# Attention units written out in a row, and a selective scan with its decay in PSUM and one place for the spread rows of B and C

**Profile.** How to read it: one execution, slowest core, us unless ns; L and a number is a source line. 1 busy time by engine, 2 the same in 40 slices (tenths; PEclk the granted TensorE clock), 3 DMA queues, 4 the chain that set the end, 5 groups by cost and what they waited for, 6 DMA issues and landing times. The chain is left out here.

```text
span 6555.7 us, 130442 instructions
## 1 busy us (share of the span) xinstructions
PE 5790.3 (88%) x40132; PEld 1876.3 (29%) x40132; DVE 5401.3 (82%) x8884; ACT 4376.6 (67%) x5001; POOL 1370.4 (21%) x1612
## 2 busy tenths in 40 slices
PE   4699985999999999999965676499999999999996
PEld 4122221333323332333212222123333333333331
DVE  4788966888888888888957999688888888888885
ACT  2477762777777777777754444177777777777774
POOL 0122211212211221122113444122212221222110
PEclk8799996999999999999977888699999999999998
DMA  3344314344334433443310000243344433443341
GB/s 124 63 71 71 58 30 74 70 86 88 68 72 88 88 67 73 88 87 62 68 35 10 0 0 0 54 82 70 73 85 87 79 69 81 88 88 63 78 77 47
DMA packets 260708, 436.39 MB, mean 67 GB/s; under 512 B 80304, under 2 KB 101936, under 8 KB 259120
## 3 DMA queue, kind: packets, MB, share of 16 engines
q1 hardware_dynamic: 260144, 428.70, 33.2%
HBM read 168.96 MB, written 47.86 MB: 33 GB/s over the span
## 5 line engine op out<-in xcount | busy, mean ns | idle before, releaser
L847 DVE TENSOR_REDUCE ffn_half_max<-banks 128x1 f32<-128x512 f32 x6144 | 3800.1, 681 | 638.6 <-PE banks L600 602.9
L721 ACT ACTIVATE ffn_probs<-banks 128x1024 f32<-128x1024 f32 x3072 | 2984.6, 1021 | 766.9 <-PE banks L617 745.1
L617 PE MATMUL banks<-ffn_q_stack,ffn_k_stack 64*128 64x512 bf16 (+1 forms) x12288 | 2466.7, 379 | 64.0 <-ACT ffn_probs L721 38.6
L600 PE MATMUL banks<-ffn_k_stack,ffn_q_stack 64*128 64x512 bf16 x6144 | 2164.4, 385 | 77.8 <-DMA ffn_q_stack<-ffn_q_parts 56.4
L627 PE MATMUL banks<-ffn_probs,ffn_v 128*32 128x512 f32 x12288 | 1636.5, 605 | 0.0
L617 PEld LDWEIGHTS banks<-ffn_q_stack,ffn_k_stack 64*128 64x128 bf16 (+1 forms) x12288 | 772.1, 94 | 1520.5 <-ACT ffn_probs L721 1021.9
L600 PEld LDWEIGHTS banks<-ffn_k_stack,ffn_q_stack 64*128 64x128 bf16 x6144 | 574.4, 94 | 921.5 <-DVE ffn_half_max L847 667.9
L847 DVE TENSOR_REDUCE first_half_max<-banks 128x1 f32<-128x512 f32 x1024 | 634.5, 682 | 105.1 <-PE banks L600 102.8
L824 POOL CAST ffn_max_parts<-ffn_negmax 128x16 bf16<-128x16 f32 x192 | 37.9, 198 | 2837.2 <-DVE ffn_negmax L852 1968.5
L721 ACT ACTIVATE first_probs<-banks 128x1024 f32<-128x1024 f32 x512 | 498.8, 1021 | 171.2 <-PE banks L617 168.5
L1373 PE MATMUL banks<-scan_hc,ident 128*128 128x512 f32 x512 | 306.8, 730 | 169.2 <-POOL scan_hc L1474 168.3
(11 more groups left out here) (223 smaller groups left out, 3783.2 us busy)
## 6 DMA issues: line engine op xcount, KB each, us to landing
ffn_k_stack<-ffn_k_parts SPq DMA_DIRECT2D x576, 128.0 KB
ffn_q_stack<-ffn_q_parts SPq DMA_DIRECT2D x576, 128.0 KB, 9.2
ffn_xk<-node_values SPq DMA_DIRECT2D x48, 512.0 KB, 4.1
ffn_xq<-node_values SPq DMA_DIRECT2D x48, 512.0 KB, 5.3
ffn_xv<-node_values SPq DMA_DIRECT2D x48, 512.0 KB, 6.4
ffn_oT<-ffn_ctx_sb SPq DMA_DIRECT2D x768, 32.0 KB, 2.0
ffn_xr<-node_values SPq DMA_DIRECT2D x48, 512.0 KB, 4.0
ffn_rspread<-reciprocals SPq DMA_DIRECT2D x192, 128.0 KB
```

The source lines that it names most:

```text
L600: nc.tensor.matmul(a_bank(key), qs[pa][rows, 4 * b + pair, qb * P:(qb + 1) * P], ks[pa][rows, 4 * b + pair, half * HALF:(half + 1) * HALF] ...
L617: return nc.tensor.matmul(out[:, b, :], ks[p][rows, at, kb * P:(kb + 1) * P], qs[p][rows, at, (g % 2) * HALF:(g % 2 + 1) * HALF], start=ma ...
L721: nc.scalar.activation(probs[:, at:at + 2, :], b_banks(key), ACT.Exp).then_inc(s.b_taken, 1)
L847: nc.vector.tensor_reduce(half_max[:, g % 2, r % 2, (r % 8) // 2, b, r // 8:r // 8 + 1], a_bank(key), AX.X, ALU.max, negate=True).then_inc ...
```

**Starting point.**

| what | value |
|---|---|
| device time, median of 3 runs (lowest to highest) | 6554.88 us (6554.55 to 6556.29) |
| profiled execution: its own time, its span | 6557.48 us, 6555.7 us |
| busy share of the span: TensorE, VectorE, ScalarE, GpSimd | 88%, 82%, 67%, 21% |
| row maxima in the long attentions, VectorE, x6144 | 3800.1 us |
| exponentials in the long attentions, ScalarE, x3072 | 2984.6 us |
| the scan's recurrence, VectorE, x128 | 433.6 us, 3387 ns each; median 3420 ns, shortest 2291 ns |
| the scan's product of B and u, VectorE, in the rows of one batch | 1.19 to 1.22 us each |
| the scan's product with C, GpSimd, x128 | 300.0 us, 2344 ns each |
| the scan's sums over states, TensorE, x512 | 306.8 us, 730 ns each |
| queues of instructions (two), bytes | 6.14 MB and 1.55 MB |
| mean granted TensorE clock | 0.941 |

**Computes.**

```python
x = x + attn_a(layernorm(x))      # 16 heads of 8, q and k normalised
x = x + ffn(layernorm(x))         # 6 nodes, each an 8-head attention over 1024 positions
x = x + attn_b(layernorm(x))      # a selective scan, below
x = x + ffn(layernorm(x))         # the same 6 nodes again

# attn_b: depthwise convolution of u, then for every channel d and state n (32 states)
def step(h, xt):
    d_t, b_t, c_t, u_t = xt
    h = h * jnp.exp(d_t[:, :, None] * A_T[None]) + b_t[:, None, :] * u_t[:, :, None]
    y = jnp.einsum('bdn,bn->bd', h, c_t)
    return (h, y)
out = (y + u * D_param) @ W_out.T
```

**Modification.** In attention, the loops of all five engines become Python loops: all units are written out in a row, and every semaphore count and address is a constant. In the scan, the decay moves from SBUF to PSUM, into the four banks that held the rows of B. The rows of B and of C of a state go by turns through one pair of banks. The product with C gets a third buffer, the adding up of a state is split into halves with the next rows of B in between, and the decay is made two states ahead.

```diff
-            with loop(nc, pe, 0, units // 2 - 1) as i:
+            for i in range(units // 2 - 1):
                 u = 2 * i + 1
                 pe_unit(pe, u, 1, "middle")
                 pe_unit(pe, u + 1, 0, "middle")
...
-        decay = [ph.sb(f"decay{k}", [P, S]) for k in range(2)]
-        hc = [ph.sb(f"hc{k}", [P, S]) for k in range(2)]
+        hc = [ph.sb(f"hc{k}", [P, S]) for k in range(3)]
-        b_bank, c_bank, y_bank = (0, 6), 2, 4
+        bc_bank, y_bank = 2, 4
+        decay = [banks[:, k:k + 2, :].rearrange("p a n -> p (a n)") for k in (0, 6)]
...
-                    def accumulate(n):
+                    def accumulate(n, half):
...
+                        return nc.tensor.matmul(banks[:, y_bank + half, :], ident[:, :],
+                                                hc[n % 3][:, half * HALF:(half + 1) * HALF],
+                                                start=(n == 0), stop=(n == N - 1))
+
+                    def spread_rows(n, parts):
                         for half in range(2):
+                            mm = nc.tensor.matmul(banks[:, bc_bank + half, :], spread[:, n, :],
+                                                  scan[parts][0:96, bass.ds(b * S + half * HALF, HALF)],
+                                                  start=True, stop=True)
+                        return mm
+
+                    wait(pe, c_out, b * N)
+                    spread_rows(0, "b_parts").then_inc(b_spread, 1)
                     for n in range(N):
-                        wait(pe, bu_ready, b * N + n - 1)
...
-                        mm.then_inc(b_spread, 1)
-                        wait(pe, c_out, b * N + n)
...
-                        mm.then_inc(c_spread, 1)
+                        pe.wait_ge(bu_ready, b * N + n + 1)
+                        spread_rows(n, "c_parts").then_inc(c_spread, 1)
                         if n >= 2:
-                            accumulate(n - 2)
...
+                            accumulate(n - 2, 0)
+                        if n < N - 1:
+                            pe.wait_ge(c_out, b * N + n + 1)
+                            spread_rows(n + 1, "b_parts").then_inc(b_spread, 1)
+                        if n >= 2:
+                            accumulate(n - 2, 1).then_inc(y_added, 1)
...
+                    def decay_of(n):
+                        wait_apart(act, nega_ready, (h_ready, b * N + n - 1))
+                        nc.scalar.activation(decay[n % 2], scan["delta"][:, bass.ds(b * S, S)], ACT.Exp,
+                                             scale=nega[:, n:n + 1]).then_inc(decay_ready, 1)
+
+                    decay_of(0)
+                    decay_of(1)
                     for n in range(N):
-
-                        wait_apart(act, nega_ready, (h_ready, b * N + n - 1), (hc_ready, b * N + n - 1))
...
-                        act.wait_ge(c_spread, b * N + n + 1)
+                        wait_apart(act, nega_ready, (hc_ready, b * N + n - 1), (c_spread, b * N + n + 1))
                         nc.scalar.activation(c_sb[n % 2][:, :].rearrange("p (a n) -> p a n", a=2),
-                                             banks[:, c_bank:c_bank + 2, :], ACT.Copy).then_inc(c_out, 1)
+                                             banks[:, bc_bank:bc_bank + 2, :], ACT.Copy).then_inc(c_out, 1)
+                        if n < N - 2:
+                            decay_of(n + 2)
...
-                        nc.vector.tensor_tensor_scan(hs[n % 2][:, :], decay[n % 2][:, :], bu[n % 2][:, :], 0.0,
+                        nc.vector.tensor_tensor_scan(hs[n % 2][:, :], decay[n % 2], bu[n % 2][:, :], 0.0,
...
-                        wait(pool, y_added, b * N + n - 1)
-                        nc.gpsimd.tensor_tensor(hc[n % 2][:, :], hs[n % 2][:, :], c_sb[n % 2][:, :],
+                        wait(pool, y_added, b * N + max(n - 2, 0))
+                        nc.gpsimd.tensor_tensor(hc[n % 3][:, :], hs[n % 2][:, :], c_sb[n % 2][:, :],
```

More of the change, by code:

```diff
@@ L809, in _ @@
             act_unit(act, 0, 0, "first")
-            with loop(nc, act, 0, units // 2 - 1) as i:
+            for i in range(units // 2 - 1):
                 u = 2 * i + 1
@@ L891, in _ @@
             dve_unit(dve, 0, 0, "first")
-            with loop(nc, dve, 0, units // 2 - 1) as i:
+            for i in range(units // 2 - 1):
                 u = 2 * i + 1
@@ L955, in _ @@
             pool_unit(pool, 0, 0, "first")
-            with loop(nc, pool, 0, units // 2 - 1) as i:
+            for i in range(units // 2 - 1):
                 u = 2 * i + 1
@@ L1079, in _ @@
             sp_unit(sp, 0, 0, "first")
-            with loop(nc, sp, 0, units // 2 - 2) as i:
+            for i in range(units // 2 - 2):
                 u = 2 * i + 1
@@ L1366, in batch @@
                 def batch(b):
-                    def accumulate(n):
+                    def accumulate(n, half):
                         pe.wait_ge(hc_ready, b * N + n + 1)
-                        if n == 0:
+                        if n == 0 and half == 0:
                             wait(pe, mix_out, b)
+                        return nc.tensor.matmul(banks[:, y_bank + half, :], ident[:, :],
+                                                hc[n % 3][:, half * HALF:(half + 1) * HALF],
+                                                start=(n == 0), stop=(n == N - 1))
@@ L1372, in accumulate @@
+                    def spread_rows(n, parts):
                         for half in range(2):
[L1373 to L1376, removed]
-                    for n in range(N):
-                        wait(pe, bu_ready, b * N + n - 1)
[L1380 to L1383, removed]
-                        mm.then_inc(b_spread, 1)
-                        wait(pe, c_out, b * N + n)
[L1386 to L1389, removed]
-                        mm.then_inc(c_spread, 1)
-                        if n >= 2:
-                            accumulate(n - 2)
@@ L1393, in batch @@
-                    accumulate(N - 2)
-                    accumulate(N - 1)
+                            mm = nc.tensor.matmul(banks[:, bc_bank + half, :], spread[:, n, :],
[4 more added lines that the diff above has]
+                    spread_rows(0, "b_parts").then_inc(b_spread, 1)
@@ L1395, in batch @@
+                    for n in (N - 2, N - 1):
+                        accumulate(n, 0)
+                        accumulate(n, 1).then_inc(y_added, 1)
                     pe.wait_ge(y_ready, b + 1)
@@ L1410, in batch @@
                 def batch(b):
+                    def decay_of(n):
[4 more added lines that the diff above has]
+                    decay_of(1)
                     for n in range(N):
-                        wait_apart(act, nega_ready, (h_ready, b * N + n - 1), (hc_ready, b * N + n - 1))
-                        nc.scalar.activation(decay[n % 2][:, :], scan["delta"][:, bass.ds(b * S, S)], ACT.Exp,
-                                             scale=nega[:, n:n + 1]).then_inc(decay_ready, 1)
-                        act.wait_ge(c_spread, b * N + n + 1)
+                        wait_apart(act, nega_ready, (hc_ready, b * N + n - 1), (c_spread, b * N + n + 1))
                         nc.scalar.activation(c_sb[n % 2][:, :].rearrange("p (a n) -> p a n", a=2),
-                                             banks[:, c_bank:c_bank + 2, :], ACT.Copy).then_inc(c_out, 1)
+                                             banks[:, bc_bank:bc_bank + 2, :], ACT.Copy).then_inc(c_out, 1)
+                        if n < N - 2:
+                            decay_of(n + 2)
                 batch(0)
@@ L1444, in batch @@
                         nc.vector.tensor_tensor(bu[n % 2][:, :].rearrange("p (a n) -> p a n", a=2),
-                                                banks[:, b_bank[n % 2]:b_bank[n % 2] + 2, :],
+                                                banks[:, bc_bank:bc_bank + 2, :],
                                                 u_conv[:, :].rearrange("p (a n) -> p a n", a=2),
```

**Effect.** The kernel now needs 2.7% less time.

| | before | after |
|---|---|---|
| device time, median (lowest to highest) | 6554.72 us (6552.53 to 6556.29), 4 runs | 6377.2 us (6372.63 to 6384.65), 4 runs |
| profiled execution, span | 6555.7 us | 6373.4 us |
| instructions in the span | 130442 | 106906 |
| busy share: TensorE, VectorE, ScalarE, GpSimd | 88%, 82%, 67%, 21% | 90%, 83%, 69%, 21% |
| mean granted TensorE clock | 0.941 | 0.948 |

The ratio is 0.973 (95% interval 0.9714 to 0.9747): 177.5 us less by the medians. The stages do not overlap, so the two traces can be cut at the moments when ScalarE takes the keys that a unit prepares at its step 0. "First" and "last" are the first and last such marks of an attention.

What follows compares the result with a forecast made beforehand. The prediction took VectorE as the scan's bound before the change, then a 3.65 us ring per state, and jumps back as attention's cost. It summed 6555 - 115 - 54 = 6386 us, with 6345 to 6450 us in 8 of 10 cases.

Steps and rivals of the forecast that it cites:

- The recurrence frees itself from GpSimd: Scan: with its decay in PSUM, VectorE's recurrence keeps near 2.3 us beside GpSimd's product, instead of 3.42 us.
- A state at 3.65 us: Scan: one state takes 3.65 us instead of 4.57 us, 128 times, gaining 118 us.
- The ring through the single pair of banks: Scan: product 1.19, rows of C 0.59, copy 1.00, rows of B 0.6, four handovers of 0.05 to 0.1 us; about 3.65.
- Less a few at the batch starts: Scan: a few us taken off the 118 us gain for the batch starts, leaving 115 us in the sum.
- The way to the other side: Scan: TensorE's clock stays low, a state takes about 5.2 us, attention gains nothing; near 6640 us; slower by over 0.2%: 0.04.
- Constant waits alone should bring nothing: Attention: steps take 2.5 us in looped and written-out units alike, so constant waits alone gain nothing.
- The jumps give 53 us in the two long attentions: Long attentions: twenty-two jumps back, at about 2.4 us each, are saved, giving 53 us.
- The short attention, three jumps of 0.5 us: Short attention: its three jumps back show about 0.5 us each to gain.
- 54 us was forecast for attention: Attention, all three: the gain from removing the jumps back, entered in the sum as 54 us.
- 115 us was forecast for the scan: Scan: 128 x 0.92 = 118 us gained, less a few at the batch starts, entered as 115 us.

**Why the total came out as forecast, and two of its terms did not.**

The kernel became 177.5 us faster, and 169 us had been forecast. The main cause is the place of the decay. With the decay in SBUF VectorE's recurrence has two inputs there, and while GpSimd's product runs into it, it takes 3.42 us instead of 2.29 us. With the decay in PSUM it takes 2.29 us all 128 times. Putting the decay alone back into SBUF brought back 95.2 us, and cutting GpSimd's product to an eighth brought the 2.29 us back with the decay still in SBUF. The rest came from writing the attention units out in a row: with that alone the kernel before became 78.9 us faster.

**The recurrence frees itself from GpSimd: right.** It was read from two facts in the trace before: the first recurrence of a batch, with GpSimd idle, took 2.29 us, and VectorE's other product, with one input from PSUM, took 1.19 to 1.22 us beside GpSimd or not. The first recurrence alone would not have settled it, for TensorE's sums and ScalarE's copies also are missing beside it; the run with GpSimd's product cut to an eighth did.

The Trainium skill, "SBUF — State Buffer", section "Who interferes with whom", says that a VectorE instruction with two inputs in SBUF contends with a GpSimd instruction that reads SBUF, that whichever comes second blocks until the first has ended, and that one with at most one SBUF input does not contend. The traces agree: GpSimd's product of 2.34 us began at 3682.34 us, the recurrence at 3683.41 us, and the recurrence ended at 3686.83 us, 2.15 us after GpSimd, nearly the 2.29 us that it takes by itself; with the decay alone put back it was 2.15 us again.

**A state at 3.65 us: too short.** The ring through the single pair of banks (product, rows of C, copy, rows of B) was seen, and put at operations of 3.4 us together and some 0.25 us of handovers. It measures 3.73 us. The handovers take 0.27 us, as forecast; the operations take 3.46 us, for the product takes 1.23 us and the copy 1.03 us where 1.19 and 1.00 us had been used. 128 x (4.57 - 3.73) is 108 us, not 118 us.

**"Less a few at the batch starts", 3 us: mis-sized.** TensorE stands idle for 7.34 us while VectorE makes the convolution, and comes back at a granted clock of 0.50 (1.2 GHz). The kernel before had this too, with VectorE busy throughout, so it cost nothing. Now TensorE is in the ring: the first three states of a batch take 4.63, 4.59 and 4.91 us, 2.9 us too much together, 11.8 us in four batches. Besides, a batch's first state had little to gain: with its short recurrence it took 3.46 to 3.56 us before, 1.0 us less than the 4.57 us counted for it, 4 us in four batches. 108 less 11.8 and 4 is 92 us; from the scan's first product to its last the traces show 93.6 us. The rest of the 96.4 us by which the stretch with the scan became shorter lies in the attention units at its ends; with attention alone in a row that stretch lost 2.3 us. The way to the other side, the lower clock for the whole scan, was thus real for three states of 32, at 4.6 to 4.9 us instead of the 5.2 us that it counted; after them the granted clock was 1.00.

**"Constant waits alone should bring nothing": wrong.** The step that failed compared steps of 2.5 us in the looped and the written-out unit, and took the step for the unit. The loss sits around the tasks (the next unit's keys and queries, the maxima, the mix): a unit fell from 93.01 to 91.82 us, while the lag stays the same where only steps run. TensorE's loop put back alone gave 92.43 us, the four other engines' loops 92.40 us, ScalarE's alone 92.16 us: about half is TensorE, and, if the parts add, most of the rest ScalarE. In the task that turns the maxima each loop brought back its own engine's delay: 0.09 us between two matmuls of TensorE, 0.11 to 0.12 us, instead of 0.03 to 0.04 us, before ScalarE's copy. What in the loop costs this was not run by itself. Most of its waits have an instruction on registers in front of them that works out the count, and 23536 instructions fewer ran in all; an engine that comes late to such a wait would still have that work to do. A loop with constant counts, which would show it, is missing. Over the 21 unit lengths from the third mark of a long attention to its last, 1.19 us each are 25 us. The second long attention gained only 19.0 us, because its first two unit lengths grew by 3.5 us and single units by 2.6 us in all.

**"The jumps give 53 us in the two long attentions": wrong for one of them.** A mean of 94.26 us over 20 units had been read as 2.4 us for every other unit, where the loop jumps back, and used for eleven jumps in each of the two attentions. The loop jumps back ten times in each, and the mean came from the first. There, 21 unit lengths sum to 24.9 us more than 21 x 93.01 us, and after the change to 3.8 us more than 21 x 91.82 us. In the second long attention every middle unit took 93.01 us, across a jump or not, and nothing could be gained.

**The short attention, three jumps of 0.5 us: too small.** It and what comes before the first mark of the long one gained 20.5 us. With TensorE's loop put back alone 4.9 us of it was lost, with the four others' 12.0 us, with ScalarE's alone nothing; in the four runs without any loop this stretch took 1007.2 to 1012.1 us, so the 4.9 us is near what the runs differ by. In one of its units TensorE stood 3.8 us for SyncE's transfer of the row maxima, and 2.0 us after the change. That points to VectorE, GpSimd or SyncE for the larger part; no run tells these apart.

So 54 us was forecast for attention and 79 us came by the medians (with attention alone in a row the kernel took 6475.78 us; the stretches of the two traces without the scan give 85.5 us), while 115 us was forecast for the scan and 98.6 us came (from its first product to its last, 93.6 us by the traces). The total was right by luck, because the two misses have opposite signs.

**What to carry to other kernels.**

Where VectorE and GpSimd work at the same time, count the SBUF inputs of VectorE's long instructions: one of them moved to PSUM took 1.13 us off a 3.42 us instruction here. The hint stood in the trace before: the product beside it, with one input already in PSUM, took the same time with GpSimd running or not. When buffers are merged to make room, add up the new ring with every handover, and price it once more at the lower clock if TensorE is in it and has just been idle. To judge a loop against written-out code compare whole units, in every stage where the loop runs: equal steps hid 1.19 us in 93 us, and one stage's jumps said nothing of the other's.

**What the runs showed of the hardware that was not expected.**

Jumps of the same loop code cost about 2.4 us each in the first long attention and nothing that can be seen in the second (93.01 us for every middle unit). The Trainium skill, "Runtime: NRT & Kernel Launch", section "Instruction fetch mechanics", says that a taken branch to a target outside the window of instructions at hand stalls the engine. The first long attention fits that: at the jump before 1378.9 us TensorE's weight load came 1.47 us late and VectorE's next maximum 1.86 us late, with nothing to wait for that the trace shows. The second does not. Why they differ stays open. Each side has jumps that cost by themselves: in the first long attention a unit across a jump took at least 1.3 us more with TensorE alone in the loop, and at least 1.6 us more with the four others.

Straight-line code is not quite even either: a few units after the change take 92.0 to 93.0 us instead of 91.82 us, 3.8 us in all in the first long attention and 2.6 us in the second. What they wait for was not looked into.
